# Batch 4's scores and inter-chunk products placed ahead of the first turn of the tokens

**Trace summary.** How to read it: one execution, slowest core, us unless ns; L and a number is a source line. 1 busy time by engine, 2 the same in 40 slices (tenths; PEclk the granted TensorE clock), 3 DMA queues, 4 the chain that set the end, 5 groups by cost and what they waited for, 6 DMA issues and landing times. The chain is left out here.

```text
span 153.3 us, 4149 instructions
## 1 busy us (share of the span) xinstructions
PE 132.0 (86%) x1453; PEld 94.7 (62%) x1453; DVE 122.3 (80%) x467; ACT 81.2 (53%) x151; POOL 60.9 (40%) x121
## 2 busy tenths in 40 slices
PE   0399476969899994999989988989999999999991
PEld 0275454525585783556677755858678778778770
DVE  4699999199557797679847999897999997796773
ACT  3278396349131315607999604796894244744320
POOL 8329226089987599594810016415300000000000
PEclk9999998699999998579999999999999999999998
DMA  4999375021011111000000000000200020002002
GB/s 142 294 274 231 64 189 141 13 48 29 14 29 41 28 34 39 2 7 4 0 0 4 0 4 2 4 0 0 68 4 0 2 68 0 6 0 68 0 0 71
DMA packets 13284, 7.38 MB, mean 48 GB/s; under 512 B 1696, under 2 KB 12976, under 8 KB 13264
## 3 DMA queue, kind: packets, MB, share of 16 engines
q1 hardware_dynamic: 12816, 6.83, 18.2%
q10 hardware_dynamic: 448, 0.30, 0.7%
HBM read 4.83 MB, written 1.05 MB: 38 GB/s over the span
## 5 line engine op out<-in xcount | busy, mean ns | idle before, releaser
L1489 DVE SCALAR_TENSOR_TENSOR xs<-bank,comb,xs 128x128 f32<-128x128 f32 x128 | 35.9, 344 | 6.7 <-PE bank L1001 6.6
L1001 PEld LDWEIGHTS bank<-w,hh 128*128 128x128 f32 x280 | 35.5, 191 | 5.8 <-ACT hh L632 1.4
L1001 PE MATMUL bank<-w,hh 128*128 128x128 f32 x280 | 37.4, 278 | 0.1
L982 PE MATMUL bank<-xnT,w 128*128 128x512 f16 x120 | 32.0, 384 | 0.6 <-DVE hh L1470 0.6
L632 ACT ACTIVATE hh<-bank 128x512 f32<-128x512 f32 x36 | 20.9, 595 | 19.1 <-PE bank L982 18.9
L942 PEld LDWEIGHTS bank<-vx,ct 64*64 64x64 f32 x512 | 16.1, 135 | 4.5 <-issue 2.6
L942 PE MATMUL bank<-vx,ct 64*64 64x17 f32 x512 | 17.6, 208 | 0.7 <-DVE y L1365 0.7
L982 PEld LDWEIGHTS bank<-xnT,w 128*128 128x128 f16 x120 | 11.1, 98 | 8.3 <-issue 1.8
L404 POOL TENSOR_TENSOR kw<-vx,tok 128x128 f32<-128x128 f32 x32 | 12.7, 427 | 6.4 <-DVE tok L1315 5.4
L887 PE MATMUL bank<-qblk,kT 128*64 128x512 f16 x96 | 14.3, 400 | 0.7 <-DVE ct L1325 0.7
L1325 DVE SCALAR_TENSOR_TENSOR ct<-bank,dd 128x512 f32<-128x512 f32 x16 | 11.0, 689 | 4.3 <-PE bank L887 4.2
(11 more groups left out here) (142 smaller groups left out, 223.7 us busy)
## 6 DMA issues: line engine op xcount, KB each, us to landing
xs<-in_x SPq DMA_DIRECT2D x4, 256.0 KB, 5.3
cx<-in_ctx SPq DMA_DIRECT2D x4, 256.0 KB, 5.7
qblk<-qT SPq DMA_DIRECT2D x32, 32.0 KB, 2.1
w<-in_w SPq DMA_DIRECT2D x2, 512.0 KB, 4.5
mr<-in_mr SPq DMA_DIRECT2D x2, 384.0 KB, 7.4
out<-xs SPq DMA_DIRECT2D x3, 256.0 KB, 2.3
gl<-in_gl SPq DMA_DIRECT2D x1, 384.0 KB, 5.2
mr<-pm SPq DMA_DIRECT2D x12, 8.0 KB, 1.9
```

The source lines that it names most:

```text
L982: ins = pe.matmul(pH[e % 2][:, :], w12[:, u, e], xnT2[:, f % 2, v], start=(i == 0), stop=(i == 2))
L1001: ins = pe.matmul(pO[n % 2][:, t * P:(t + 1) * P], hh[:, e, t * P:(t + 1) * P], w2[:, e], start=True, stop=True)
L1489: ins = V.scalar_tensor_tensor(ob[:, a], src[:, t * P:(t + 1) * P], comb[:, f % 2, t, e:e + 1], (ob if e else x2)[:, a], ALU.mult, ALU.add)
```

**Old kernel.**

| what | value |
|---|---|
| median of 3 runs | 154.6 us (154.49 to 155.87) |
| profiled execution, its own time | 155.84 us |
| span in the profile | 153.3 us |
| mean granted clock of TensorE | 0.963 |
| TensorE busy | 132.0 us (86%) |
| VectorE busy | 122.3 us (80%) |
| ScalarE busy | 81.2 us (53%) |
| GpSimd busy | 60.9 us (40%) |

**Computes.**

```python
q = layernorm(x); k = v = ctx                       # (8, 256, 128)
gate_in = concat([q, k, v])
itilde, ftilde = gate_in @ Wi.T + bi, gate_in @ Wf.T + bf
csum = cumsum(log_sigmoid(ftilde))
Dtilde = where(lower_triangle, csum_i - csum_j, -inf) + itilde_j
max_d = max_j(Dtilde);  D = exp(Dtilde - max_d)
C = (qh @ kh.T) * D / sqrt(16)
h = (C @ vh) / (maximum(abs(sum_j C), exp(-max_d)) + 1e-6)
x = x + groupnorm_per_head(h) * gn_w + gn_b
t = layernorm(x)
w = top2(softmax(t @ router_w))
x = x + sum_e w_e * (silu(t @ w1_e) @ w2_e) + sigmoid(t @ sg) * ((silu(t @ gate) * (t @ up)) @ down)
```

**Change tried.** In TensorE's list, both halves of the scores of batch 4 and its inter-chunk product move ahead of the first turn. In ScalarE's list, the two decays of batch 4 move up, one ahead of the normalisation of batch 0's tokens and one between those of batch 0 and batch 1. In VectorE's list, the masked states of batch 4 go ahead of the denominator of batches 2 and 3, and the weighing of batch 4's scores and `between(4)` go ahead of their variance. No operation is added or removed.

```diff
@@ ScalarE @@
             head_exp(0)
             square(2)
+            decay(4, 0)
             normalise_again(0)
+            decay(4, 1)
             normalise_again(1)
             square(3)
-            decay(4, 0)
-            decay(4, 1)
             head_log(1)
             decay(5, 0)
             head_exp(1)
@@ TensorE @@
             pairs(4, 0)
             states(4)
             pairs(4, 1)
+            scores(4, 0)
+            inter(4)
+            scores(4, 1)
             xn_turn(0)
             pairs(5, 0)
-            inter(4)
             pairs(5, 1)
-            scores(4, 0)
             states(5)
             logits(0)
             hidden(0, 0)
-            scores(4, 1)
             intra(4, 0)
             pairs(6, 0)
             intra(4, 1)
@@ VectorE @@
             token_stats(0)
             between(3)
             sums(3)
+            masked_states(4)
             denominator(1)
-            masked_states(4)
+            weigh_scores(4, 0)
+            between(4)
+            weigh_scores(4, 1)
             variance(1)
-            between(4)
+            masked_states(5)
             refine_root(1)
             xn_low(0)
-            weigh_scores(4, 0)
-            masked_states(5)
             take_logits(0)
             route_top(0)
-            weigh_scores(4, 1)
             route_chosen(0)
             route_weights(0)
             sums(4)
```

**Forecast.** TensorE was taken to bound this stretch, with its clock half lost there. From 154.6 us, minus 0.7 saved on the second score product, plus 1.3 for a new clock fall, gave 155.2 us, range 152.7 to 157.0.

**After the run.** The kernel now needs 2.8% more time.

The changed kernel is slower: 159.49 us median of 4 runs (158.44 to 159.97), against 154.74 us (154.49 to 155.87) for the kernel before in the same comparison. The ratio is 1.0283, 95% interval 1.0209 to 1.0358. Executions of one kernel differ here in time and in granted clock: on one chip the kernel before took 152.37 to 158.68 us, at mean granted clocks of 0.943 to 0.985. Traces, one execution each, are compared from one common point.

What follows compares the result with a forecast made beforehand.

Steps and rivals of the forecast that it cites:

- the price of the half clock: Products of batch 4 and 5 behind 67: a clock fall behind the new gap costs 1.3 us.
- TensorE would idle some 2 us ahead of the logits: Ahead of the logits, TensorE, out of other work from about 64.0, idles some 2 us; ScalarE's copy comes near 64.7.
- The turn would start near 62.0: First turn of the tokens starts near 62.0 instead of 60.74, as scores(4,1) must wait for VectorE's first weighing.
- At full clock the first hidden product takes 0.8 us, and the clock falls only behind it: First hidden product takes 0.8 us instead of 1.30, ending near 67.2 as before; any half speed falls behind 67.
- 2.5 to 3 us of work at half speed, of which later waits give back more than half: Products of batch 4 and 5 behind 67: about 2.5 to 3 us at half speed, 1.3 us counted after later waits.
- 0.7 us saved by the second score product standing earlier: Behind the first hidden product: scores(4,1), moved ahead of the turn, saves 0.84 us less small delays, about 0.7 us.
- If the clock stays full, the time is 152.6 us: Ahead of the logits: copy less late, gap near 1 us, clock full, 152.6 us; chance of over 1% faster 0.29.

**Why the prediction was wrong.**

Main cause of the 2.8%: the change made TensorE wait 1.96 us for the inputs of the logits, the granted clock fell to 0.50 (1.2 GHz) in that wait and stayed there for 10.2 us, and the dense work behind it ran at half speed. With that one wait filled by matmuls whose results nobody reads, and nothing else altered, the clock stayed at 1.00 and the changed kernel took 155.82 us; with only the other new wait filled, 1.58 us ahead of the second score product, the clock fell again and it took 159.09 us. With both filled the ratio to the kernel before fell from 1.0283 to 1.0105. What makes up the 1% that stays is not shown. In the traces the stretch from the parting of the orders (`pairs(4,0)`) to the first down product takes 15.78 us with both waits filled, level with the 15.82 us of the kernel before as it ran.

The failed step is the price of the half clock. The prediction named the event, a fall of the clock behind a new and longer gap, and put it at 1.3 us, after later waits; in the traces it cost 4.1 us (19.92 us from the parting of the orders to the first down product with the change alone, 15.78 us with both waits filled). Point by point:

- *TensorE would idle some 2 us ahead of the logits.* Right: 1.96 us. The chain was as told, with its links 0.5 to 0.9 us later than forecast. ScalarE's copy of the turned tokens stood behind a logarithm that waited 2.98 us for VectorE's variance, which came behind both weighings. The turn of the tokens had ended at 61.67; the copy began at 63.46. On such waiting in line the Trainium skill's page "TensorE: Matmul & The Clock Gate", section "Architectural detail", says that "ACT/DVE are strict FIFO", and the trace agrees: once both halves of the split, this copy and VectorE's low half, were listed ahead of the logarithm and the variance, the copy began 0.03 us after the turn instead of 1.79 us.
- *The turn would start near 62.0 on the time scale of the trace before.* It came at 61.02 in a trace that was 1.75 us ahead, so at 62.8: 0.8 us late. VectorE began the first weighing at 59.43, right behind the four operations of the denominator, though the scores for it had been ready since 58.21, and the second score product, which stands ahead of the turn, waited for that weighing until 60.25.
- *At full clock the first hidden product takes 0.8 us, and the clock falls only behind it.* Wrong: the clock fell at 64.5, inside the wait, and the product took 1.44 us.
- *2.5 to 3 us of work at half speed, of which later waits give back more than half.* Wrong, and the largest miss. The clock stayed low for 10.2 us, and TensorE was busy nearly all of it: 32 small intra-chunk products took 1.89 us instead of 1.11, six score products 1.49 instead of 0.84. Between the hidden product and the first down product there was no long wait to absorb this; the prediction had named no row for the waits that it counted on. The old order, with 6.9 us of half clock in its trace, lost only 1.3 us by it (15.82 against 14.49 us with its own gap filled). There other engines set part of the pace: with the gap filled TensorE waited 0.34 us for a decay of ScalarE and 0.44 us for the low half of the tokens, where at half clock it did not wait.
- *0.7 us saved by the second score product standing earlier.* Not there: with both waits filled the new order needs 15.78 us and the old order as it ran 15.82. With its own gap filled the old order needs 14.49 us, so at full clock the new one is 1.3 us longer; it waits twice, for the weighing and for the logits.
- *If the clock stays full, the time is 152.6 us.* Not shown: with both waits filled the clock stayed full in this stretch, and the median was 156.17 us. That way also had the gap ahead of the logits stay near 1 us. With the split of the tokens moved ahead of the variance that gap shrank to 0.15 us, but the clock then fell behind another wait.

The same page of the Trainium skill, in "What's actually happening", says that there are two states, that the throttled one is the default and that activity releases it. The traces agree on the two states and on activity: from 65 to 74 us the clock of the changed kernel is 0.50, with the waits filled it is 1.00 in the same work, and in every trace of the changed kernel and its variants a fall in this stretch came inside a wait of TensorE or at most 1.1 us behind one. Which state is the default no run here shows: in the first 5 us, ahead of TensorE's first matmul, the profile has the clock at 1.00.

What stays open: a second half-clock stretch of 3.4 us near 100 us accompanies +0.95 us in the trace of the changed kernel. Over all eight traces, the four that have such a stretch take 80.8 to 81.2 us from the first down product to the end, the four without it 79.3 to 80.0. It is there too with only the logits' wait filled, where the clock had not fallen earlier, and it is absent with both waits filled and with the second score product put back. So it does not hang on the first fall; what brings it was not tried. And the gain of filling the old order's gap, 1.3 us in a trace, was not measurable in the times: ratio 0.9959 (0.9871 to 1.0047). The old order may not lose its clock there each time: one of its executions took 152.37 us at a mean clock of 0.985, which leaves some 4.5 us at half clock in all, less than the 6.9 us of the traced one. Whether that is the 1% that stays was not tested.

**What to carry to other kernels.**

Work that is moved forward to fill a gap of TensorE can move the gap: follow every consumer of the engines whose lists it lengthens, here the variance on VectorE, to the next call at which TensorE runs dry, and then to the call after that. Price a fall of the clock by the work that stands behind the gap: here 10.2 us at half clock cost 4.1 us where TensorE was busy throughout, and 6.9 us cost 1.3 us where other engines set part of the pace. Unneeded matmuls in one wait at a time tell the clock from the wait, and one wait from another.

**What was not expected of the hardware.**

Two waits of similar length had opposite effects. Whether a wait lets the clock fall is not told by its length alone: 1.50 us ahead of the second score product left it at 1.00 (with the later wait for the logits filled), while 1.17 us ahead of the intra-chunk products, with the split moved forward, was followed by 6.8 us at 0.50. That second kernel had waited 1.44 us ahead of its second score product as well, about 6 us before the clock fell; what the two waits did together was not separated. And the low state lasted 10.2 us, in three traces, although TensorE was busy again from 65 us on in the changed kernel, 0.5 us after the fall.
